# First attention of a two-layer transformer kernel: staging of keys and queries for groups 1 to 3 on GpSimd, and the key copies of two chunks on ScalarE

## The chip, the cores and the metric

One core of one Trainium2 chip. The metric is the device time of one execution in microseconds; lower is better. The median of three executions of the kernel before is 1631.74 us. Engines are TensorE (PE, with PEld for its weight loads), VectorE (DVE), ScalarE (ACT), GpSimd (POOL) and SyncE (SP), which issues the transfers.

## The reference

`x` has 2048 tokens of 128 features, all in float32. Four residual blocks follow each other, each behind a layer norm. Only the first is touched.

```python
def _L0_attn_ref(x, w_qkv, w_proj, q_norm_w, k_norm_w):
    # 16 heads of 8 features, one sequence of 2048 tokens
    qkv = x @ w_qkv.T
    q, k, v = ...
    q, k = _rms_norm(q, q_norm_w), _rms_norm(k, k_norm_w)
    q, k = _rope(q, k, cos, sin)
    attn = jnp.einsum('bhqd,bhkd->bhqk', q, k) * scale
    attn = jnp.where(causal, -jnp.inf, attn)
    out = jnp.einsum('bhqk,bhkd->bhqd', jax.nn.softmax(attn, axis=-1), v)
    return out @ w_proj.T
...
x = x + _L0_attn_ref(_layernorm(x), ...)   # causal attention, RMS norm and rotary embedding on q and k
x = x + _L0_ffn_ref(_layernorm(x), ...)    # product in the frequency domain, folded to one matrix
x = x + _L1_attn_ref(_layernorm(x), ...)   # linear attention
x = x + _L1_ffn_ref(_layernorm(x), ...)    # second softmax attention over gated experts, 8 heads
```

## The kernel before, in words

The tokens lie in 16 tiles of 128, four tiles to a chunk of 512. The first attention works in four **groups** of four heads (`GH`), and in a group by chunks of queries; `BLOCKS0` gives the order of the blocks (group, chunk): group 0's last chunk comes behind (1, 0) and (1, 1).

Each product of queries and keys is a matmul in fp32r whose operands carry a high and a low part. So the rotated keys of a group are **staged**: `stage_keys` (line 1349) writes into `stagek`, per head 32 columns, a rounded copy in two places (1351, 1352) and the remainder (1353), for all 16 tiles in one instruction each. `stage_queries` (1356) does the same for queries (1359 to 1362), with a memset of the column that will hold the maximum. Its target `queries(g)` is `stageq` for groups 0 and 2 and `xnT` for 1 and 3. TensorE then transposes one chunk at a time into PSUM (`chunk_transposes`, line 729): steps `k` for keys, `q` for queries and `q2` for queries with their maximum. A key chunk is copied from PSUM to `kM` head by head, since each head occupies 32 partitions of its own: ScalarE does heads 0 and 1 (line 1083) and VectorE heads 2 and 3 (line 1393) for chunks in `K_SHARED`; for the others ScalarE does all four. ScalarE copies queries to `qT` (1087).

A block has two passes. First come the maxima (step `max`): TensorE multiplies a query tile with keys (line 773, masks by 777), VectorE reduces over the keys (1406, or 1403 with the mask added); step `m` (1414, 1415) writes the negated maximum into the staged queries. Later come the scores again (step `S`, 792 and 795), ScalarE's exponential (1102), and the product with the values (step `V`, 807) into the bank `ACC`. Steps `O` and `F` (1110, 729, 1423, 1425) bring the output back and divide.

**Order.** `preparation0` lists transposes and maxima with costs, `paced` gives each a place, and `merge` weaves them with the scores and products to one list `SEQ0`. Every engine walks `SEQ0` in order and does its own part of each step, so an engine's queue is fixed and a step that waits holds up all behind it. The results of `k`, `q`, `q2`, `max` and `F` pass through a ring of three PSUM banks, 4, 5 and 7 (`RING0`): `take` lets TensorE write a bank only once the user three turns earlier has been read out; for a key chunk that is both ScalarE's and VectorE's copies (`wait_keys`, 709).

Group 0 is normed, rotated and staged by VectorE in two halves before `SEQ0` begins. For heads 4 to 15 the work is shared: ScalarE squares (1094), GpSimd sums (1705 to 1707), ScalarE takes the root (1113, with two table loads around), VectorE the reciprocals at step `("rest", 1)` (1346), and **GpSimd norms and rotates** (`norm_and_rotate`, 596; lines 601 to 616), then clears half of `kM1` (1716). At each step `stagek` GpSimd copies the group's values into `stagev` (1723), for groups 2 and 3 behind a wait for the last V product of the group two earlier. VectorE's own part of that step, for groups 1 to 3, waits for the rotation (`s_roped`) and for the previous group's last key transposes, and stages the keys; at step `stageq` it stages the queries.

The second attention (from about 640 us on) and the blocks between are not touched.

## Time and profile before

| | us |
|---|---|
| median of three executions | 1631.74 (1629.95 to 1634.58) |
| the profiled execution, its own time | 1631.0 |
| its span, first to last instruction | 1629.2 |
| TensorE marked busy | 1532.1 (94%) |
| VectorE busy | 1271.5 (78%) |
| ScalarE busy | 948.4 (58%) |
| GpSimd busy | 837.6 (51%) |
| mean granted TensorE clock, share of full speed | 0.985 |

How to read it: times are from one execution, in microseconds from the start of the span. Matmuls are pipelined and their ends are modelled, so a busy TensorE is not TensorE at its peak. The chain of waits follows the last instruction back to what released it, step by step. A timeline line gives start, duration, engine, line and operands; in brackets stands the idle time before it and the instruction that ended it. The granted clock is 1.00 at 2.4 GHz and 0.50 at 1.2 GHz.

### The profile page before, as it was taken

What the parts mean: (1) busy time and instruction counts of PE and PEld (TensorE: products, weight loads), DVE (VectorE), ACT (ScalarE), POOL (GpSimd) and SP (SyncE); (2) the same over time, 40 slices, a digit from 0 to 9 for tenths busy, and PEclk for the clock granted to TensorE, in tenths of its full rate; (3) what the DMA queues carried; (4) which work ended last, traced back from release to release, by engine and by line L of the source; (5) the groups of instructions that cost most, each with busy time, mean ns of one, the idle gap of its engine ahead of it and who ended that gap; (6) DMA issues with size and microseconds to landing.
All of it is one profiled execution on the core that took longest, in us unless ns stands there. A gap on an engine that the chain in (4) does not pass through costs nothing.

```text
span 1629.2 us, 27834 instructions
## 1 busy us (share of the span) xinstructions
PE 1532.1 (94%) x8374; PEld 990.3 (61%) x8374; DVE 1271.5 (78%) x2584; ACT 948.4 (58%) x1602; POOL 837.6 (51%) x949
## 2 busy tenths in 40 slices
PE   6889999999999987779999999999999999999998
PEld 5456655565565566657667566566566566665565
DVE  7898887787678447678788888788888887878765
ACT  5355567757755664355655755655656656556653
POOL 3820000000001125669678788689699699698553
PEclk9899999999999998889999999999999999999999
DMA  2000000000000000000000000000000000000000
GB/s 66 1 1 1 1 1 1 1 2 1 1 1 1 1 13 13 1 13 1 1 13 1 1 13 2 13 1 1 13 1 1 13 1 1 1 1 1 1 7 20
DMA packets 13673, 9.40 MB, mean 6 GB/s; under 512 B 3744, under 2 KB 13536, under 8 KB 13536
## 3 DMA queue, kind: packets, MB, share of 16 engines
q1 hardware_dynamic: 13536, 7.63, 1.7%
q8 instruction: 79, 1.29, 0.3%
q14 instruction: 58, 0.48, 0.1%
HBM read 6.58 MB, written 1.05 MB: 5 GB/s over the span
## 4 chain that ended last, share of the span: by engine, by line
PE 62%; POOL 18%; DVE 11%; issue 5%; ACT 3%; DMA 0%; DVEq 0%; SPq 0%; ACTq 0%; POOLq 0%
PE ps L773 9%; PE ps L990 9%; PE ps L807 8%; PE ps L792 8%; PE ps L957 5%; PE ps L978 4%; POOL gs L1785 4%; PE ps L979 4%; PE ps L729 4%; POOL gsum L1786 3%; POOL z L631 3%; POOL onm L625 3%; POOL h_qk L1787 2%; DVE mxp L1406 2%; DVE den L1636 2%
## 5 line engine op out<-in xcount | busy, mean ns | idle before, releaser
L1263 ACT ACTIVATE pbuf<-ps 128x512 f32<-128x512 f32 x512 | 301.7, 600 | 166.2 <-PE ps L979 162.5
L1102 ACT ACTIVATE pbuf<-ps 128x1024 f32<-128x1024 f32 (+3 forms) x320 | 280.6, 897 | 192.0 <-PE ps L795 101.8
L1406 DVE TENSOR_REDUCE mxp<-ps 128x1 f32<-128x512 f32 (+2 forms) x432 | 280.2, 686 | 68.4 <-PE ps L773 52.6
L1636 DVE TENSOR_TENSOR den<-den,pbuf 128x1024 f32<-128x1024 f32 x224 | 310.5, 1386 | 1.9
L990 PE MATMUL ps<-pbuf,h_v 128*64 128x512 f32 x1024 | 247.9, 605 | 0.0
L773 PE MATMUL ps<-kM,qT 128*128 128x512 f32 (+3 forms) x640 | 231.7, 412 | 14.7 <-ACT kM L1083 7.6
L1588 DVE TENSOR_TENSOR gt<-ps,gate 128x320 f32<-128x320 f32 x384 | 180.8, 483 | 78.5 <-POOL h_v L1795 47.6
L1249 ACT ACTIVATE relu<-ps 128x512 f32<-128x512 f32 x256 | 152.2, 599 | 145.1 <-PE ps L957 113.1
L1609 DVE CUSTOM_DVE_ANT_0 relu<-ps,relu 128x512 f32<-128x512 f32 x256 | 174.4, 684 | 65.5 <-PE ps L957 56.3
L978 PE MATMUL ps<-q1T,k1T 128*128 128x512 f32 x512 | 214.5, 419 | 10.7 <-ACT pbuf L1263 9.2
L979 PE MATMUL ps<-q2T,k2T 65*128 65x512 f32 x512 | 203.4, 397 | 0.0
L792 PE MATMUL ps<-qT,kM 128*128 128x512 f32 (+3 forms) x640 | 199.6, 381 | 0.3 <-ACT qT L1087 0.2
L773 PEld LDWEIGHTS ps<-kM,qT 128*128 128x128 f32 x640 | 113.0, 190 | 131.5 <-DVE mxp L1406 74.3
L1785 POOL TENSOR_TENSOR gs<-gt 128x384 f32<-128x384 f32 x112 | 133.9, 1196 | 35.7 <-DVE gt L1588 35.7
L625 POOL TENSOR_TENSOR onm<-on,topk 128x320 f32<-128x320 f32 x108 | 110.7, 1029 | 78.8 <-DVE on L1650 78.8
L807 PE MATMUL ps<-pbuf,stagev 128*32 128x512 f32 (+3 forms) x1280 | 150.3, 541 | 0.1
L631 POOL TENSOR_TENSOR z<-z,onm 128x320 f32<-128x320 f32 x108 | 141.9, 1319 | 0.0
L792 PEld LDWEIGHTS ps<-qT,kM 128*128 128x128 f32 x640 | 117.9, 190 | 32.3 <-ACT pbuf L1102 18.6
L939 PE MATMUL ps<-wh,xh 128*128 128x320 f32 x384 | 126.4, 329 | 11.0 <-DVE gt L1588 10.1
L990 PEld LDWEIGHTS ps<-pbuf,h_v 128*64 128x64 f32 x1024 | 62.1, 136 | 119.4 <-issue 95.5
L1723 POOL COPY stagev<-qkv 128x512 f32<-128x512 f32 x4 | 2.5, 630 | 246.0 <-PE ps L807 246.0
L978 PEld LDWEIGHTS ps<-q1T,k1T 128*128 128x128 f32 x512 | 97.0, 190 | 41.7 <-ACT pbuf L1263 33.8
(258 smaller groups left out, 2712.5 us busy)
## 6 DMA issues: line engine op xcount, KB each, us to landing
wraw<-in_Wkv SPq DMA_DIRECT2D x16, 160.0 KB, 2.7
wraw<-in_Wq SPq DMA_DIRECT2D x8, 160.0 KB, 2.3
x<-in_x SPq DMA_DIRECT2D x4, 256.0 KB, 3.8
out<-x SPq DMA_DIRECT2D x4, 256.0 KB, 2.3
wqkv<-in_wqkvT SPq DMA_DIRECT2D x1, 192.0 KB, 3.7
masks<-in_masks SPq DMA_DIRECT2D x1, 128.0 KB, 4.7
dft<-in_dft SPq DMA_DIRECT2D x1, 128.0 KB, 2.2
wout<-in_Wo SPq DMA_DIRECT2D x2, 64.0 KB, 2.3
```

The lines of the kernel that those rows point to most:

```text
L631: eng.tensor_tensor(z[:, n], z[:, n], onm[:, i - 1], ALU.add).then_inc(s_z, 1)
L773: mm = pe.matmul(ps[:, bank, w * a:w * (a + 1)], qT[:, g % 2, P * it:P * (it + 1)], kM[g % 2][:, h + a, CH * b:CH * b + w], start=a == 0, ...
L792: mm = pe.matmul(ps[:, b, off:CH], kM[g % 2][:, h, P * jt:P * (jt + 1)], qT[:, g % 2, CH * c + off:CH * (c + 1)], start=True, stop=jt < TP ...
L807: mm = pe.matmul(ps[32 * h:32 * h + 32, ACC, off:CH], stagev[:, g % 2, jt, h, :], pbuf0[:, u % NP0, h % 2, off:CH], start=jt == 0, stop=jt ...
L978: pe.matmul(ps[:, i, :], k1T[h % 2][:, t], q1T[h % 2][:, q], start=True, stop=False)
L979: pe.matmul(ps[:, i, :], k2T[h % 2][0:D1 + 1, t], q2T[h % 2][0:D1 + 1, q], start=False, stop=True).then_inc(s_sc1, 1)
L990: mm = pe.matmul(ps[64 * i:64 * i + 64, ACC, :], h_v[:, h % 2, 2 * m + i, :], pbuf1[:, u % NP1, i, :], start=m == 0, stop=m == M1 - 1, til ...
L1102: nc.scalar.activation(pbuf0[:, u % NP0, :, off:CH], ps[:, b:b + 2, off:CH], ACT.Exp, scale=float(D0) ** -0.5).then_inc(s_exp, 1)
L1263: nc.scalar.activation(pbuf1[:, u % NP1, i, :], ps[:, i, :], ACT.Exp, scale=float(D1) ** -0.5).then_inc(s_exp1, 1)
L1406: v.tensor_reduce(mxp[:, i, h:h + n, b], sc.rearrange("p (h k) -> p h k", h=n), AX.X, ALU.max).then_inc(s_read0d, 1)
L1636: v.tensor_tensor(dn, dn, w, ALU.add).then_inc(s_den1, 1)
L1785: link(g_.tensor_tensor(gs[:], t[:, :, 0:2, :], t[:, :, 2:4, :], ALU.add))
```

## The change

`stage_keys` and `stage_queries` move out of VectorE's program and take an engine as argument. VectorE calls them for group 0 as before. For groups 1 to 3 GpSimd calls them, with the same instructions: the keys right behind its copy of the values in step `stagek`, the queries in step `stageq`. GpSimd's wait for the previous group's last key transposes stands behind its copy of the values; the wait for the rotation goes, since the rotation stands ahead of the staging on the same queue. The pairs (0, 2) and (0, 3) leave `K_SHARED`, so ScalarE copies all four heads of these two key chunks and VectorE none.

```diff
--- before.py
+++ after.py
@@ -186,7 +186,7 @@
     return seq
 
 
-K_SHARED = ((0, 2), (0, 3), (1, 0), (1, 1), (1, 2), (1, 3), (2, 0), (2, 1), (3, 0), (3, 1))
+K_SHARED = ((1, 0), (1, 1), (1, 2), (1, 3), (2, 0), (2, 1), (3, 0), (3, 1))
 K_BY_DVE = {step: i + 1 for i, step in enumerate(K_SHARED)}
 
 
@@ -629,6 +629,20 @@
                 n = TPC * c + i - 1
                 queue.wait_ge(s_onm, TPC * mc + i)
                 eng.tensor_tensor(z[:, n], z[:, n], onm[:, i - 1], ALU.add).then_inc(s_z, 1)
+
+        def stage_keys(eng, order_after, g, tiles):
+            gk = qkv[:, tiles, D + 32 * g:D + 32 * (g + 1)].rearrange("p n (h d) -> p n h d", d=D0)
+            eng.tensor_copy(stagek[:, tiles, :, D0:2 * D0].bitcast(F32R), gk)
+            order_after(eng.tensor_copy(stagek[:, tiles, :, 0:D0].bitcast(F32R), gk))
+            return eng.tensor_tensor(stagek[:, tiles, :, 2 * D0:3 * D0], gk, stagek[:, tiles, :, 0:D0], ALU.subtract)
+
+        def stage_queries(eng, order_after, g, tiles):
+            gq = qkv[:, tiles, 32 * g:32 * (g + 1)].rearrange("p n (h d) -> p n h d", d=D0)
+            to = queries(g)
+            eng.tensor_copy(to[:, tiles, :, 2 * D0:3 * D0].bitcast(F32R), gq)
+            eng.tensor_copy(to[:, tiles, :, 0:D0].bitcast(F32R), gq)
+            order_after(eng.memset(to[:, tiles, :, 24:32 if g == 1 else 25], 0.0))
+            return eng.tensor_tensor(to[:, tiles, :, D0:2 * D0], gq, to[:, tiles, :, 0:D0], ALU.subtract)
 
         block = ctx.enter_context(nc.Block())
 
@@ -1346,42 +1360,18 @@
                     ins = v.reciprocal(m, m)
                 return ins
 
-            def stage_keys(g, tiles):
-                gk = qkv[:, tiles, D + 32 * g:D + 32 * (g + 1)].rearrange("p n (h d) -> p n h d", d=D0)
-                v.tensor_copy(stagek[:, tiles, :, D0:2 * D0].bitcast(F32R), gk)
-                link(v.tensor_copy(stagek[:, tiles, :, 0:D0].bitcast(F32R), gk))
-                v.tensor_tensor(stagek[:, tiles, :, 2 * D0:3 * D0], gk, stagek[:, tiles, :, 0:D0],
-                                ALU.subtract).then_inc(s_stagek, 1)
-
-            def stage_queries(g, tiles):
-                gq = qkv[:, tiles, 32 * g:32 * (g + 1)].rearrange("p n (h d) -> p n h d", d=D0)
-                to = queries(g)
-                v.tensor_copy(to[:, tiles, :, 2 * D0:3 * D0].bitcast(F32R), gq)
-                v.tensor_copy(to[:, tiles, :, 0:D0].bitcast(F32R), gq)
-                link(v.memset(to[:, tiles, :, 24:32 if g == 1 else 25], 0.0))
-                v.tensor_tensor(to[:, tiles, :, D0:2 * D0], gq, to[:, tiles, :, 0:D0],
-                                ALU.subtract).then_inc(s_stageq, 1)
-
             dve.wait_ge(s_pconst, 1)
             for k, tiles in enumerate(halves):
                 dve.wait_ge(s_qkvev, NT // 2 * (k + 1))
                 squares(first, tiles)
                 link(roots(first, tiles, k + 1))
                 link(norm_and_rotate(v, link, first, tiles))
-                stage_keys(0, tiles)
-                stage_queries(0, tiles)
+                stage_keys(v, link, 0, tiles).then_inc(s_stagek, 1)
+                stage_queries(v, link, 0, tiles).then_inc(s_stageq, 1)
 
             for step in SEQ0:
                 kind = step[0]
-                if kind == "stagek" and step[1]:
-                    dve.wait_ge(s_roped, 1)
-                    wait_turn(dve, ring0, ("k", step[1] - 1, NC - 1))
-                    stage_keys(step[1], slice(0, NT))
-                elif kind == "stageq" and step[1]:
-                    if step[1] >= 2:
-                        wait_turn(dve, ring0, ("q2", step[1] - 2, NC - 1))
-                    stage_queries(step[1], slice(0, NT))
-                elif kind == "k" and step[1:] in K_BY_DVE:
+                if kind == "k" and step[1:] in K_BY_DVE:
                     _, g, c = step
                     wait_turn(dve, ring0, step)
                     if g >= 2:
@@ -1722,6 +1712,14 @@
                     gv = qkv[:, :, 2 * D + 32 * g:2 * D + 32 * (g + 1)].rearrange("p n (h d) -> p n h d", d=D0)
                     g_.tensor_copy(stagev[:, g % 2, :, :, 0:D0], gv).then_inc(s_stagev, 1)
                     pool.wait_ge(s_stagev, g + 1)
+                    if g:
+                        wait_turn(pool, ring0, ("k", g - 1, NC - 1))
+                        stage_keys(g_, link, g, slice(0, NT)).then_inc(s_stagek, 1)
+                elif step[0] == "stageq" and step[1]:
+                    g = step[1]
+                    if g >= 2:
+                        wait_turn(pool, ring0, ("q2", g - 2, NC - 1))
+                    stage_queries(g_, link, g, slice(0, NT)).then_inc(s_stageq, 1)
                 elif step == ("F", NG - 1, NC - 1):
                     pool.wait_ge(s_sc, 2 * N0)
                     g_.memset(sq2[:].bitcast(F32), 0.0)
```

Three places in the queues. Line numbers of the changed file differ: 1351 to 1353 are 635 to 637, 1359 to 1362 are 642 to 645, 1083 is 1097, 1393 is 1383, 1406 is 1396, 1403 is 1393, 1723 is 1713 and 1716 is 1706.

GpSimd, from the end of the rotation; `stagek` are staged keys, `xnT` group 1's staged queries. Before:

```order
L615 TENSOR_TENSOR qkv<-qkv,tmp 128x16x12x4
L616 TENSOR_TENSOR qkv<-qkv,tmp 128x16x12x4
L1716 MEMSET kM 128x4096
L1723 COPY stagev<-qkv 128x64x8 x3
L1695 TENSOR_SCALAR rstd<-meanvar 128x4
```

and now:

```order
L615 TENSOR_TENSOR qkv<-qkv,tmp 128x16x12x4
L616 TENSOR_TENSOR qkv<-qkv,tmp 128x16x12x4
L1706 MEMSET kM 128x4096
L1713 COPY stagev<-qkv 128x64x8
L635 CAST stagek<-qkv 128x64x8
L636 CAST stagek<-qkv 128x64x8
L637 TENSOR_TENSOR stagek<-qkv,stagek 128x64x8
L642 CAST xnT<-qkv 128x64x8
L643 CAST xnT<-qkv 128x64x8
L644 MEMSET xnT 128x64x8
L645 TENSOR_TENSOR xnT<-qkv,xnT 128x64x8
L1713 COPY stagev<-qkv 128x64x8
```

Seven instructions of group 1 stand between the first and the second copy of the values, and seven each behind the second and the third.

VectorE, around the start of group 1's staging; the `ISA` rows are maxima with the mask. Before:

```order
L1403 ISA ps,mxp<-ps,maskb 128x384
L1403 ISA mxp 128x1
L1351 CAST stagek<-qkv 128x64x8
L1352 CAST stagek<-qkv 128x64x8
L1353 TENSOR_TENSOR stagek<-qkv,stagek 128x64x8
L1403 ISA ps,mxp<-ps,maskb 128x384
L1403 ISA mxp 128x1
L1403 ISA ps,mxp<-ps,maskb 128x384
L1403 ISA mxp 128x1
L1393 CAST kM<-ps 32x512 x2
L1406 TENSOR_REDUCE mxp<-ps 128x1 x3
L1359 CAST xnT<-qkv 128x64x8
```

and now:

```order
L1393 ISA ps,mxp<-ps,maskb 128x384
L1393 ISA mxp 128x1
L1393 ISA ps,mxp<-ps,maskb 128x384
L1393 ISA mxp 128x1
L1393 ISA ps,mxp<-ps,maskb 128x384
L1393 ISA mxp 128x1
L1383 CAST kM<-ps 32x512 x2
L1396 TENSOR_REDUCE mxp<-ps 128x1 x3
L1413 RECIPROCAL rden<-ps 128x16
L1415 TENSOR_TENSOR xn<-ps,rden 128x4x32
```

The staging of keys and of queries is gone, and the casts to `kM` follow the maxima directly.

ScalarE, at chunk (0, 2) and then (0, 3); `pbuf` is an exponential. Before:

```order
L1102 ACTIVATE pbuf<-ps 128x1024
L1083 ACTIVATE kM<-ps 32x512 x2
L1113 ACT_TABLE_LOAD
L1113 ACTIVATE ms<-ms,eps 128x32x12
L1116 ACT_TABLE_LOAD
L1116 ACTIVATE stdp<-stdp 128x16
L1102 ACTIVATE pbuf<-ps 128x1024
L1083 ACTIVATE kM<-ps 32x512 x2
```

and now:

```order
L1116 ACTIVATE pbuf<-ps 128x1024
L1097 ACTIVATE kM<-ps 32x512 x4
L1127 ACT_TABLE_LOAD
L1127 ACTIVATE ms<-ms,eps 128x32x12
L1130 ACT_TABLE_LOAD
L1130 ACTIVATE stdp<-stdp 128x16
L1116 ACTIVATE pbuf<-ps 128x1024
L1097 ACTIVATE kM<-ps 32x512 x4
```

Each of the two copies is four activations long, and the root of `ms` with its table loads stands behind the first.

## Rows read from the trace of the kernel before

**Rows 1.** The page, part 1: busy time of each engine and share of the span.
```profile
PE 1532.1 (94%) x8374; PEld 990.3 (61%) x8374; DVE 1271.5 (78%) x2584; ACT 948.4 (58%) x1602; POOL 837.6 (51%) x949
```

**Rows 2.** Windows: stretch, length, busy us of each engine, then granted clock.
```profile
55.80:59.20 3.40, 0.52 (x2) 0.19 (x1) 3.33 (x6) 1.58 (x3) 1.94 (x1) 0.99 0.00 0
59.20:65.80 6.60, 6.46 (x16) 4.40 (x17) 6.16 (x15) 0.81 (x1) 6.52 (x3) 0.50 0.01 2
...
72.40:76.20 3.80, 3.70 (x17) 2.44 (x18) 2.66 (x5) 0.98 (x2) 3.72 (x4) 0.55 0.00 0
92.30:94.60 2.30, 0.05 (x1) 0.00 (x0) 2.27 (x4) 1.20 (x2) 1.19 (x2) 1.00 0.00 0
94.60:100.60 6.00, 5.92 (x35) 2.90 (x35) 5.84 (x13) 3.22 (x4) 0.00 (x0) 1.00 0.00 0
...
120.00:250.00 130.00, 129.85 (x795) 78.31 (x794) 111.73 (x209) 77.18 (x93) 0.00 (x0) 1.00 0.01 1
300.00:380.00 80.00, 80.00 (x503) 49.24 (x500) 66.22 (x132) 47.13 (x58) 0.61 (x1) 1.00 0.01 1
```

**Rows 3.** Chain of waits, 100 to 480 us, shares by line.
```profile
by line: PE ps L773 33.2%; PE ps L807 26.2%; PE ps L792 25.5%; PE ps L729 5.1%; PE ps L795 3.6%; ACT kM L1083 2.9%; issue 1.7%; PE ps L777 1.4%; DVE xnT L1362 0.2%; ACT pbuf L1102 0.1%; DVE xnT L1361 0.1%; DVE xn L1425 0.1%; DVE rden L1423 
```

**Rows 4.** VectorE's timeline: start, us, instruction, idle before it and its releaser.
```profile
49.60 1.40 DVE L1393 CAST kM<-ps 32x512 fp32r<-32x512 f32 x2
51.03 3.68 DVE L1406 TENSOR_REDUCE mxp<-ps 128x1 f32<-128x512 f32 x6
54.63 2.55 DVE L1346 RECIPROCAL ms<-ms 128x192 f32<-128x192 f32 x2
```

**Rows 5.** ScalarE's timeline: two copies of key heads, and four.
```profile
49.84 1.17 ACT L1083 ACTIVATE kM<-ps 32x512 fp32r<-32x512 f32 x2
...
274.17 2.37 ACT L1083 ACTIVATE kM<-ps 32x512 fp32r<-32x512 f32 x4
```

**Rows 6.** TensorE's timeline.
```profile
51.10 0.47 PE L773 MATMUL ps<-kM,qT 128*128 128x512 f32 x1 [0.53 <-ACT kM L1083]
...
94.62 0.66 PE L729 MATMUL ps<-ident,stagek 128*128 128x128 f32 x4 [2.27 <-DVE stagek L1353]
...
101.53 0.63 PE L729 MATMUL ps<-ident,xnT 128*128 128x128 f32 x4 [0.85 <-DVE xn L1425]
```

**Rows 7.** GpSimd's timeline, from the first memsets to group 3's values.
```profile
16.19 0.53 POOL L1678 MEMSET stageq<- 128x512 f32 x1 [8.45 <-DVE ndft L1330]
...
57.27 2.85 POOL L601 TENSOR_TENSOR qkv<-qkv,ms 128x1536 f32<-128x1536 f32 x1 [7.39 <-DVE ms L1346]
...
89.30 3.52 POOL L1716 MEMSET kM<- 128x4096 f32 x1
92.88 0.68 POOL L1723 COPY stagev<-qkv 128x512 f32<-128x512 f32 x1
250.06 0.61 POOL L1723 COPY stagev<-qkv 128x512 f32<-128x512 f32 x1 [156.50 <-PE ps L807]
340.14 0.61 POOL L1723 COPY stagev<-qkv 128x512 f32<-128x512 f32 x1 [89.47 <-PE ps L807]
```

**Rows 8.** GpSimd: durations of line 1754, and line 1802 among the groups by form.
```profile
L1754 POOL TENSOR_TENSOR xl<-xnT,xh x4: 1270/1271/1281, 627.2 to 643.0; 128x512 fp32r<-128x512 f32 x4
...
L1802 POOL TENSOR_TENSOR kd<-k1T 128x512 fp32r<-128x512 f32 x16 | 26.3, 1643 | 0.0
```

**Rows 9.** VectorE: line 1351 (min/median/max ns), and the end of group 1's keys.
```profile
L1351 DVE CAST stagek<-qkv x5: 293/418/2217, 27.0 to 379.1; 128x512 fp32r<-128x512 f32 x3, 128x256 fp32r<-128x256 f32 x2
...
93.87 0.69 DVE L1353 TENSOR_TENSOR stagek<-qkv,stagek 128x512 f32<-128x512 f32 x1
```

**Rows 10.** TensorE's timeline: group 2's first key and query transposes.
```profile
256.51 0.60 PE L729 MATMUL ps<-ident,stagek 128*128 128x128 f32 x4
...
262.84 0.60 PE L729 MATMUL ps<-ident,stageq 128*128 128x128 f32 x4
```

## The prediction

> **What bounds the kernel now.** I read the views from the coarse to the fine. The page comes first: TensorE is marked busy for 94% of the span [rows 1]. That is an average over stages with different limits, so the first attention is read by windows [rows 2]. The reader is to see two regimes there. From 120 to 250 us and from 300 to 380 us TensorE is busy for 129.85 of 130 us and for 80.00 of 80. Before 102 us it has holes: 0.52 us of work in the 3.4 us from 55.8, and 0.05 in the 2.3 us from 92.3. The chain of waits says the same of 100 to 480 us: PE 33.2 + 26.2 + 25.5% on three lines, and VectorE's lines have 0.1 or 0.2% each [rows 3]. So VectorE, though busy for 111.73 of those 130 us, ends no wait there. What counts is when TensorE leaves the early stretch; every microsecond that it leaves later or earlier is carried to the end.
>
> The hole at 92.3 us is the one that this change touches. TensorE's queue reaches the transposes of group 1's first key chunk and stands still for 2.27 us until VectorE's `stagek` is written [rows 6]. VectorE starts that staging at 90.88 us; its first cast takes 2217 ns, against a median of 418 over the five executions of the line [rows 9], because GpSimd's 3.52 us memset at 89.30 and its copy at 92.88 run at the same time [rows 7].
>
> The Trainium skill says, in "SBUF — State Buffer", section "Who interferes with whom", that VectorE in a two-port mode and GpSimd take one port pair in turn, each for a whole instruction. The trace agrees, with 2217 against 418 ns; by that rule staging on GpSimd alone, with VectorE reading PSUM only, is not slowed, and the sum below would stand as it is.
>
> **Part 1: ScalarE copies all four heads of (0, 2) and (0, 3).** VectorE loses 2 x 2 casts, 1.40 us each pair [rows 4]. ScalarE gains two activations each time. Four take 2.37 us where two take 1.17 [rows 5], so the copy of (0, 2), which starts at 49.84, ends at 52.21 instead of 51.01. TensorE's ring has three banks, and its third user after the key transposes waits for that copy: it starts at 51.10 before, released by ScalarE [rows 6], and at 52.3 now, 1.2 later. VectorE works off the two maxima that are already there while it would have cast, and then stands idle. I place the next four: the first is ready at 52.75; the following ones come behind the scores that TensorE issues in between, from 53.7 at 0.61 us each (3.68 us for six, [rows 4]), and end at 55.55. The reciprocals of `ms` start there instead of at 54.63, 0.9 later. Bounds: 1.4 earlier (the pair of casts simply gone) to 1.2 later (the whole wait passed on). I take +0.9, since the same ring wait is in the trace of before and the new one is longer. ScalarE's square root is no limit: two table loads and it stand behind the copy, and it ends at 54.1.
>
> For (0, 3) ScalarE's four copies stand behind an exponential and end at about 56.6 + 2.37 = 59.0, as VectorE's pair does now at 59.2; VectorE is then some 0.4 us ahead. That buys nothing, since the next thing that TensorE lacks is GpSimd's.
>
> **Part 2: group 1's staging.** The rotation starts when the reciprocals end: at 57.27 before [rows 7], at 58.2 now. From there GpSimd runs without an idle gap to the end of the copy of the values, 92.88 + 0.68 = 93.56, now 94.5. Behind it come two casts of 128x512 and a subtraction. A copy of this shape takes 0.61 us [rows 7]; the subtraction of 128x512 with fp32r output takes 1270 to 1281 ns [rows 8]. Keys: 0.61 + 0.61 + 0.08 for the link + 1.27 = 2.6, so `stagek` is there at 97.1 where VectorE had it at 94.57 (93.87 + 0.69 [rows 9]). Bounds for the 2.6: 2.2 from a subtraction at the 1.86 ns per element of L601 (2.85 us for 1536 elements), and 4.1 from casts twice as long with the 1643 ns that `kd`, also fp32r, needs beside VectorE [rows 8]. I take 2.6, since nothing of VectorE's reads SBUF twice there.
>
> So TensorE's stand ends 2.5 us later. Queued behind that wait are all scores and V products, on TensorE's one queue; ScalarE's exponentials wait with them. Against it stands what VectorE no longer does. From the key transposes to group 1's first query transposes TensorE has 6.00 us of the trace, 5.92 of them busy [rows 2], and then waits 0.85 more, with VectorE's query staging and the reading of F behind it [rows 6]. This wait of 0.9 goes: VectorE casts to 99.3, does three maxima to 101.2 and F to 101.7. GpSimd's queries take 0.61 + 0.61 + 0.53 (a memset of 128x512, [rows 7]) + 0.1 + 1.27 = 3.1 and are ready at 100.2. TensorE gets there at 97.15 + 6.00 = 103.15, against 101.53. That is **+1.6 us** so far.
>
> **Part 3: the clock.** Before, the hole from 55.8 to 59.2, with 0.52 us of work, is followed by 6.6 us at a granted clock of 0.50 (1.2 GHz), and a later hole by 3.8 us at 0.55; the hole of 2.3 us at 92.3 is followed by 1.00 (2.4 GHz) [rows 2]. The new hole starts when TensorE is done, some 0.4 us earlier than the 92.3 of before, and lasts to 97.15: over 5 us of nothing, longer than the one that was followed by half clock. TensorE is back to back behind it, so half a low stretch is lost: 1.9 (of 3.8) to 3.3 us (of 6.6). I take **+2.3**, nearer to the short one, since the work behind is dense. If the clock stays, it is 0.
>
> "TensorE: Matmul & The Clock Gate", section "What's actually happening", of the Trainium skill puts it as "the default state is throttled, and activity releases the throttle". The rows at 59.2 us agree; by this rule the second term is paid, and without it the sum would end at +1.6.
>
> **Part 4: groups 2 and 3.** VectorE loses some 1.5 us of keys and 1.6 to 1.9 of queries each time. Nothing on the chain waits for them: 0. The new GpSimd steps stand behind the wait for the V products, released at 250.06 and 340.14 [rows 7]. Group 2's keys are then ready at 250.67 + 2.6 = 253.3 and its queries at 256.4; TensorE asks at 256.51 and 262.84 [rows 10]. Group 3's are ready at 347, some 35 us ahead of their use. The cover is 3 and 6 us; a GpSimd that ran at half the speed would use up the first. ScalarE's copies and all of the second attention stay as they are.
>
> **Sum.** +1.6 + 2.3 = +3.9 us on the profiled execution's own 1631.0 (span 1629.2), so 1634.9. The median of the runs shown, 1631.74, lies 0.7 above that execution, which gives 1635.6. A measurement of this kernel can tell about 0.3%, 4.9 us, from no change.
>
> **The rivals.**
> - *The clock holds.* The hole is later but TensorE keeps 2.4 GHz, as it did behind the hole at 92.3. Against it is the length. +1.6: 1633.3.
> - *The handover is on time.* The reciprocals are not late, or even 1.4 us earlier, because VectorE is free of the casts. Keys are then ready at 96.2 or 94.8, TensorE at the queries at 102.2 or 100.8: +0.7 to -0.8, so 1630.9 to 1632.4. For it is that VectorE is busy nearly throughout; against it the ring wait at 51.10.
> - *GpSimd is slow.* It needs 4.1 instead of 2.6 us for the keys: +5.4, so 1637.1. For it is `kd`'s 1643 ns; against it are the copies' 0.61.
> - *VectorE was the limit after all* (the other side, faster). Between 49 and 101 us it sheds 2.8 us of casts, 3.6 of keys and some 1.9 of queries, and later 2 x 3.4. If TensorE's marked busy time hides waits for VectorE's maxima, so that each freed microsecond is one of time, that is 8.3 to 15 us: 1617 to 1623. It decides if more than half of this counts and the keys' lateness takes no more than 2.5 back. Against it are windows of 80.00 in 80 and a chain with nothing of VectorE.
>
> **How the numbers follow.** Forecast 0.50, clock holds 0.20, on time 0.15, GpSimd slow 0.10, faster 0.05. The likeliest gives 1635.6. The range of 8 in 10 reaches from the on-time case at 1630.9 to above the forecast with 3.3 for the clock and the slow GpSimd together (+1.6 + 3.3 + 1.5 = 6.4, 1638.1), with 1 us of scatter of the runs: 1630.5 to 1639.0. Slower by over 0.3% (above 1636.6) is a third of the forecast and most of the slow GpSimd: 0.25. Faster by over 0.3% (below 1626.8) is the last rival and a little scatter: 0.06. The rest, 0.69, is within.
>
> **What would show it.** `stagek` of group 1 written by GpSimd at about 97 us, TensorE's transposes released by it, and a granted clock of about 0.5 behind them; the wait at 51.10 moved to 52.3; the rotation starting at 58.2; group 2's and 3's transposes waiting for nobody. The forecast is wrong if the rotation starts before 57.3, if the hole behind 92 us ends before 96, or if windows beyond 120 us become shorter than before.

## The result, and the profile after

| | before | after |
|---|---|---|
| median, us | 1631.46 (1629.78 to 1635.58, 9 executions) | 1635.81 (1635.08 to 1638.62, 9 executions) |
| ratio, 95% interval | | 1.0022 (1.0014 to 1.0031) |
| span of the profiled execution | 1629.2 | 1633.5 |
| mean granted TensorE clock | 0.985 | 0.982 |

The change makes the kernel 0.22% slower: 3.6 us by the ratio (2.3 to 5.1), 4.35 by the medians. That is below the 0.3% that a measurement was said to tell from no change, but its interval leaves out zero. The forecast was 1635.6.

First the page of the changed kernel, part 1, in the form of [rows 1]:

```profile
PE 1536.0 (94%) x8374; PEld 992.0 (61%) x8374; DVE 1258.8 (77%) x2559; ACT 951.0 (58%) x1606; POOL 852.6 (52%) x970
```

VectorE has 12.7 us less to do and GpSimd 15.0 more, so the work did move, and it bought no time. Then the windows, with the columns of [rows 2]: the stretch around the first copy of four heads, the hole before group 1's keys, two stretches behind it, and the dense stretches.

```profile
48.00:54.30 6.30, 5.53 (x19) 4.07 (x18) 3.36 (x5) 5.29 (x8) 2.65 (x1) 0.57 0.00 1
95.90:99.00 3.10, 0.02 (x1) 0.00 (x0) 0.56 (x3) 1.18 (x2) 2.95 (x5) 0.81 0.00 0
99.00:104.20 5.20, 5.19 (x17) 2.62 (x18) 3.10 (x5) 1.17 (x2) 2.80 (x4) 0.50 0.00 0
104.20:107.10 2.90, 2.90 (x19) 1.59 (x18) 1.94 (x5) 2.05 (x2) 0.00 (x0) 0.93 0.00 0
120.00:250.00 130.00, 129.85 (x800) 78.36 (x799) 110.71 (x214) 77.27 (x95) 0.00 (x0) 1.00 0.00 1
300.00:380.00 80.00, 79.81 (x501) 48.47 (x499) 65.56 (x125) 46.42 (x57) 5.62 (x8) 1.00 0.00 1
```

TensorE is busy for 129.85 of 130 us, as before. In 300 to 380 us there is 79.81 where 80.00 stood: 0.19 us of idle time that the kernel before did not have, with 5.62 us of GpSimd in the window instead of 0.61. In the third row the granted clock is 0.50 (1.2 GHz), where it was 1.00 (2.4 GHz) behind the hole before.

TensorE's timeline, against [rows 6]:

```profile
54.30 0.50 PE L787 MATMUL ps<-kM,qT 128*128 128x512 f32 x1 [0.77 <-ACT kM L1097]
...
99.01 1.12 PE L743 MATMUL ps<-ident,stagek 128*128 128x128 f32 x4 [3.08 <-POOL stagek L637]
...
107.10 0.66 PE L743 MATMUL ps<-ident,xnT 128*128 128x128 f32 x4
...
352.79 0.63 PE L743 MATMUL ps<-ident,oT 128*128 128x128 f32 x4 [0.19 <-DVE mxp L1396]
```

The releaser of the key transposes is now GpSimd's subtraction (637), and the query transposes wait for nobody. GpSimd's timeline, against [rows 7]:

```profile
60.19 5.68 POOL L601 TENSOR_TENSOR qkv<-qkv,ms 128x1536 f32<-128x1536 f32 x2 [9.54 <-DVE ms L1360]
...
92.19 3.52 POOL L1706 MEMSET kM<- 128x4096 f32 x1
95.77 0.61 POOL L1713 COPY stagev<-qkv 128x512 f32<-128x512 f32 x1
96.45 0.61 POOL L635 CAST stagek<-qkv 128x512 fp32r<-128x512 f32 x1
97.01 0.61 POOL L636 CAST stagek<-qkv 128x512 fp32r<-128x512 f32 x1
97.70 1.25 POOL L637 TENSOR_TENSOR stagek<-qkv,stagek 128x512 f32<-128x512 f32 x1
...
350.14 1.29 POOL L645 TENSOR_TENSOR xnT<-qkv,xnT 128x512 f32<-128x512 f32 x1
```

Keys take 96.45 to 98.95, that is 2.5 us. What the reader is to see besides is what stands ahead of them: a memset of 3.52 us that group 1's keys don't need, and the copy of the values.

The chain of waits, 100 to 480 us, against [rows 3]:

```profile
by line: PE ps L787 32.7%; PE ps L821 26.4%; PE ps L806 25.1%; PE ps L743 5.2%; PE ps L809 3.5%; ACT kM L1097 2.9%; issue 1.8%; PE ps L791 1.4%; DVE mxp L1396 0.3%; DVE ps L1393 0.2%; DVE stageq L1405 0.2%; ACT pbuf L1116 0.1%; DVE mx L1404
```

TensorE still carries it. But `DVE mxp`, `DVE ps` and `DVE stageq` have joined with 0.3, 0.2 and 0.2%, although VectorE has less to do. The 0.19 us of the two views above is one such place.

**Where the time came from.** The moments below are from one profiled execution each. "Rotation" is the start of GpSimd's line 601, "keys" and "queries" are TensorE's first transposes of group 1, "values" is GpSimd's copy for group 3, and "behind" is GpSimd's first write of `rstd` behind the attention (`TENSOR_SCALAR`, line 1695 before, 1685 after).

| us | rotation | keys | queries | values | behind |
|---|---|---|---|---|---|
| before | 57.27 | 94.62 | 101.53 | 340.14 | 491.56 |
| after | 60.19 | 99.01 | 107.10 | 345.58 | 497.38 |
| later by | 2.92 | 4.39 | 5.57 | 5.44 | 5.82 |

So 2.92 us come about before the rotation (not all of it by the change, as e1 and e2 show below), 1.47 between rotation and keys, 1.18 between keys and queries, nothing in the 238 us that follow, and 0.38 behind group 3's values. The spans differ by only 4.3: from "behind" to the end of the span, where all kernels of this study run the same code, the twelve profiles take 1136.1 (the change) to 1141.2 us (f2). A span alone is therefore no evidence for a term of a microsecond; I use the stretches above, and the ratios of many executions.

### The profile page after: what moved, and what is told of

The parts are those of the page before. It is cut to its first block, busy times and chain, and to the rows that moved or that the text cites. A ratio compares the mean times of both kernels' runs of the same rounds, so it can differ in the third digit from the quotient of the medians.

```text
span 1633.5 us, 27736 instructions
## 1 busy us (share of the span) xinstructions
PE 1536.0 (94%) x8374; PEld 992.0 (61%) x8374; DVE 1258.8 (77%) x2559; ACT 951.0 (58%) x1606; POOL 852.6 (52%) x970
## 3 DMA queue, kind: packets, MB, share of 16 engines
q8 instruction: 79, 1.29, 0.3%
## 4 chain that ended last, share of the span: by engine, by line
PE 61%; POOL 20%; DVE 10%; issue 5%; ACT 4%; DMA 0%; DVEq 0%; SPq 0%; ACTq 0%; POOLq 0%
PE ps L1004 9%; PE ps L787 9%; PE ps L821 8%; PE ps L806 8%; PE ps L971 5%; PE ps L992 4%; POOL gs L1783 4%; PE ps L743 4%; PE ps L993 4%; POOL gsum L1784 3%; POOL z L631 3%; POOL onm L625 3%; POOL h_qk L1785 2%; DVE den L1626 2%; DVE gt L1578 1%
## 5 line engine op out<-in xcount | busy, mean ns | idle before, releaser
L992 PEld LDWEIGHTS ps<-q1T,k1T 128*128 128x128 f32 x512 | 97.0, 190 | 41.6 <-ACT pbuf L1277 33.6
```

The costliest lines, as they stand in the source:

```text
L992: pe.matmul(ps[:, i, :], k1T[h % 2][:, t], q1T[h % 2][:, q], start=True, stop=False)
```

## The experiments

In the table "copies" is what the copies of (0, 2) and (0, 3) by ScalarE alone cost the rotation (0.9 to 1.2, see e2; the table takes 0.9 throughout); the next three columns are the trace's stretches, and "sum" adds their differences to before's.

| kernel | copies | rotation to keys | keys to queries | values to behind | sum | measured, us (95%) |
|---|---|---|---|---|---|---|
| before | 0 | 37.35 | 6.91 | 151.42 | | |
| the change | +0.9 | 38.82 | 8.09 | 151.80 | +3.9 | +3.6 (2.3 to 5.1) |
| e1, staging alone | 0 | 38.84 | 6.87 | 151.85 | +1.9 | +1.5 (-0.2 to 3.3) |
| e2, copies alone | +0.9 | 37.36 | 7.90 | 151.44 | +1.9 | +2.0 (0.5 to 3.4) |
| e3, groups 2 and 3 alone | 0 | 37.30 | 6.92 | 151.84 | +0.4 | +1.1 (-0.3 to 2.4) |
| e4, keys of 1 on VectorE | 0 | 37.65 | 7.25 | 151.85 | +1.1 | -1.0 (-2.3 to 0.5) |
| f1, the change, hole filled | +0.9 | 38.87 | 5.66 | 151.82 | +1.6 | +0.5 (-0.8 to 2.0) |
| f2, before, hole filled | 0 | 37.34 | 6.92 | 151.36 | -0.1 | 0.0 (-1.6 to 1.6) |
| g1, keys first | +0.9 | 34.67 | 7.06 | 151.84 | -1.2 | -3.1 (-4.4 to -1.6) |
| g2, keys first, shared copies | 0 | 34.96 | 5.91 | 151.85 | -3.0 | -3.9 (-5.5 to -2.1) |
| h2, g2 again | 0 | 34.83 | 5.91 | 151.80 | -3.1 | -2.6 (-3.9 to -1.1) |
| h1, g2, groups 2 and 3 on VectorE | 0 | 34.93 | 5.90 | 151.33 | -3.5 | -2.9 (-4.4 to -1.5) |

"Measured" is the ratio to the kernel before, of 9 to 12 executions each, times 1632 us. "Sum" rests on one execution each, so it holds what the clock did in that execution.

The two parts add up: e1 and e2 have +1.5 and +2.0, the change +3.6. The copies, which the change took off VectorE to relieve it, cost about as much as the staging, as far as the intervals tell.

### e1: the staging alone

The change with `K_SHARED` as it was:

```diff
-K_SHARED = ((1, 0), (1, 1), (1, 2), (1, 3), (2, 0), (2, 1), (3, 0), (3, 1))
+K_SHARED = ((0, 2), (0, 3), (1, 0), (1, 1), (1, 2), (1, 3), (2, 0), (2, 1), (3, 0), (3, 1))
```

> The change without its second part: GpSimd stages groups 1 to 3, but VectorE keeps its half of the key copies of (0, 2) and (0, 3). My theory (the time is lost at the handover of group 1's keys, and the rotation starts late because ScalarE copies alone): rotation starts at about 57.3 us as before, stagek of group 1 is ready at 96.1, TensorE stands 4 us instead of 2.3, its first query transposes come 0.7 us later than before; +0.7 if the clock holds behind the hole, +2.5 to +3 if it falls, so about 1632 to 1634.5. Rival A (the copies by ScalarE are the whole cost): as before or faster, 1631 or less. Rival B (VectorE was the limit): 1620 to 1625.

Measured: 1634.57 us against 1632.52, ratio 1.0009 (0.9999 to 1.002). TensorE's stand before the keys, and the windows of it and of what follows:

```profile
98.55 1.11 PE L743 MATMUL ps<-ident,stagek 128*128 128x128 f32 x4 [5.21 <-POOL stagek L637]
```

```profile
93.34:98.55 5.21, 0.00 (x0) 0.00 (x1) 0.53 (x3) 1.16 (x2) 5.00 (x6) 0.95 0.00 0
98.55:105.42 6.87, 6.87 (x35) 3.43 (x36) 4.95 (x9) 3.23 (x4) 2.79 (x4) 0.79 0.00 0
```

The hole is 5.21 us, where this run was expected to have 4 and the prediction's third part said over 5; the clock behind it is 0.79 over 6.87 us: it fell, for part of the stretch. The rotation starts at 59.71, not at the expected 57.3 (see the account of the prediction), and from there on the keys are 1.5 us later. The interval of -0.2 to +3.3 us holds both expected outcomes, +0.7 with the clock kept and +2.5 to +3 with it lost, so the time alone doesn't tell them apart. It leaves no room for a VectorE that was the limit. The chain of waits of 88 to 100 us says what that stretch consists of:

```profile
by line: POOL qkv L616 30.1%; POOL kM L1706 29.3%; POOL qkv L615 15.1%; POOL stagek L637 10.5%; PE ps L743 9.3%; POOL stagev L1713 5.2%; POOL stagek L635 5.1%; POOL stagek L636 4.8%; PE ps L787 3.5%; issue 2.2%; POOLq L518 0.1%
```

Of these 12 us the memset (`kM`, 1706) has 29.3%, more than the three staging lines together (20.4%). This is the row that led to g1 and g2.

### e2: the copies alone

The kernel before with one line changed:

```diff
-K_SHARED = ((0, 2), (0, 3), (1, 0), (1, 1), (1, 2), (1, 3), (2, 0), (2, 1), (3, 0), (3, 1))
+K_SHARED = ((1, 0), (1, 1), (1, 2), (1, 3), (2, 0), (2, 1), (3, 0), (3, 1))
```

> The change's second part alone: ScalarE copies all heads of (0, 2) and (0, 3), VectorE stages all groups. My theory: rotation starts 0.9 us or more later than 57.3, VectorE's staging of group 1 waits for it and ends about 1 us later, so +0.5 to +1.5 us, 1632 to 1633. Rival A (these copies are the whole cost): +4, 1635.5. Rival B (VectorE was the limit, it has 2.8 us less to do): 1629 or less.

Measured: 1633.66 us against 1632.52, ratio 1.0012 (1.0003 to 1.0021): slower. ScalarE, TensorE and GpSimd in its timeline:

```profile
49.83 2.39 ACT L1083 ACTIVATE kM<-ps 32x512 fp32r<-32x512 f32 x4
...
52.27 0.50 PE L773 MATMUL ps<-kM,qT 128*128 128x512 f32 x1 [0.77 <-ACT kM L1083]
...
58.16 5.66 POOL L601 TENSOR_TENSOR qkv<-qkv,ms 128x1536 f32<-128x1536 f32 x2 [8.55 <-DVE ms L1346]
```

The ring wait ends at 52.27 (forecast 52.3) and the rotation starts at 58.16 (forecast 58.2). That the numbers meet so exactly is in part luck: this execution was 0.26 us ahead at 46 us, and its granted clock from 48 to 54 us is 0.72, where the kernel before had 1.00. The clean comparison is g1 (below), which has the same copies and a clock of 1.00 there. Measured from TensorE's second query transposes of group 0, first the kernel before, then g1 (the ring wait of before, 51.10, and its rotation, 57.27, are in [rows 6, 7]):

```profile
46.34 0.63 PE L729 MATMUL ps<-ident,stageq 128*128 128x128 f32 x4 [1.11 <-DVE stageq L1415]
```

```profile
46.07 0.63 PE L743 MATMUL ps<-ident,stageq 128*128 128x128 f32 x4 [1.33 <-DVE stageq L1405]
...
51.99 0.50 PE L787 MATMUL ps<-kM,qT 128*128 128x512 f32 x1 [1.70 <-ACT kM L1097]
...
57.89 5.67 POOL L601 TENSOR_TENSOR qkv<-qkv,ms 128x1536 f32<-128x1536 f32 x2 [8.28 <-DVE ms L1360]
```

The ring wait ends 5.92 instead of 4.76 us behind that point, 1.2 later, and the rotation starts 11.82 instead of 10.93 behind it, 0.9 later (1.2 in e2). That carries Part 1.

The hole of e2 is 5.31 us, and in its windows

```profile
90.21:95.50 5.29, 0.01 (x1) 0.00 (x0) 5.26 (x4) 1.17 (x2) 4.19 (x2) 0.71 0.00 0
95.50:100.00 4.50, 4.48 (x17) 2.22 (x18) 3.54 (x8) 1.18 (x2) 0.00 (x0) 0.58 0.00 0
```

the clock is 0.58 behind it. The keys being 0.9 later explains only a part of a hole that is 3.0 us longer than before's. The rest is that TensorE comes to the keys at 90.21 instead of 92.35, and most of that is the earlier fall of the clock in before's profile, at 72 us [rows 2]. These windows (stretch, length, TensorE's busy time, granted clock, DMA share and GB/s) show two stretches of the change, then one of e4:

```profile
75.00:80.00 5.00, 5.00 (x23) 0.50 0.00 0
80.00:85.00 5.00, 5.00 (x22) 0.59 0.00 0
```

```profile
75.00:80.00 5.00, 4.74 (x27) 1.00 0.00 0
```

Between 70 and 85 us some executions run for a while at half clock and some do not. Counted from the start of the rotation, TensorE is done with all that stands ahead of the keys, and the keys are there, so many us later:

| profile | copies | granted clock 70 to 75, 75 to 80, 80 to 85 us | TensorE done | keys | hole |
|---|---|---|---|---|---|
| e1 | shared | 1.00, 1.00, 1.00 | 33.6 | 38.8 | 5.2 |
| e4 | shared | 1.00, 1.00, 1.00 | 33.6 | 37.7 | 4.0 |
| before | shared | 0.78, 0.88, 1.00 | 35.1 | 37.4 | 2.3 |
| e3 | shared | 0.99, 0.67, 1.00 | 35.1 | 37.3 | 2.2 |
| e2 | ScalarE alone | 1.00, 1.00, 1.00 | 32.1 | 37.4 | 5.3 |
| g1 | ScalarE alone | 1.00, 1.00, 1.00 | 32.1 | 34.7 | 2.6 |
| the change | ScalarE alone | 0.89, 0.50, 0.59 | 35.7 | 38.8 | 3.1 |

So the length of the hole is settled by two things, when the keys come and whether TensorE was slowed on its way to them. With the same copies and the same keys on VectorE as the kernel before, e4 has a hole of 4.0 us; the 2.3 of before is the length in an execution whose clock had fallen at 72 us. The copies themselves bring TensorE some 0.4 us sooner (90.21 against e4's 90.62). Whether the 1.0 us of clock that e2 lost comes from its copies or from that chance, one execution doesn't tell.

### e3: groups 2 and 3 alone

The change, with group 1 left to VectorE and the copies shared:

```diff
+                if kind == "stagek" and step[1] in (1,):
+                    dve.wait_ge(s_roped, 1)
+                    wait_turn(dve, ring0, ("k", step[1] - 1, NC - 1))
+                    stage_keys(v, link, step[1], slice(0, NT)).then_inc(s_stagek, 1)
...
-                    if g:
+                    if g and g not in (1,):
```

> Only groups 2 and 3 are staged by GpSimd; group 1's staging and all key copies are as before. My theory: no change, 1631.5, and TensorE's transposes of groups 2 and 3 wait for nobody. Rival B (VectorE was the limit): 3 to 7 us faster, VectorE sheds 2 x 3.4 us. Rival C (GpSimd's staging behind the V products is late at groups 2 and 3, and part of the +4.3 is lost there): +1 to +2.

Measured: 1633.9 us against 1632.52, ratio 1.0007 (0.9998 to 1.0015). Taking 6.8 us of work (the prediction's 2 x 3.4) off VectorE there gains nothing (0.3 us at most, by the interval); the time alone would also allow the +1 to +2 of the expected rival C, which the trace puts at 0.4. From the values of group 2 to those of group 3 it is 90.0 us (251.81 to 341.83), as in the kernel before (250.06 to 340.14, 90.1). What it costs shows in VectorE's timeline behind group 3's queries, first the kernel before, then e3:

```profile
345.31 0.18 DVE L1415 TENSOR_SCALAR stageq<-mx 128x16 fp32r<-128x16 f32 x1
345.39 2.48 DVE L1406 TENSOR_REDUCE mxp<-ps 128x1 f32<-128x512 f32 x4
```

```profile
347.06 0.67 DVE L1411 TENSOR_SCALAR stageq<-mx 128x16 fp32r<-128x16 f32 x1
347.63 2.47 DVE L1402 TENSOR_REDUCE mxp<-ps 128x1 f32<-128x512 f32 x4
```

The write of 16 negated maxima takes 0.67 instead of 0.18 us, and the reductions behind it are later by that; TensorE, through the ring, then stands for 0.19 us. The stretch as a whole is 0.4 us longer; where its other 0.2 arise isn't shown. In the changed kernel the same instruction starts at 350.81 and takes 0.65:

```profile
350.81 0.65 DVE L1405 TENSOR_SCALAR stageq<-mx 128x16 fp32r<-128x16 f32 x1
351.37 2.47 DVE L1396 TENSOR_REDUCE mxp<-ps 128x1 f32<-128x512 f32 x4
```

It ends at 351.46; GpSimd's subtraction, 1.29 us from 350.14, ends at 351.43. So the small write stood still until GpSimd was through.

The Trainium skill's "SBUF — State Buffer", section "Who interferes with whom", names `tensor_scalar` among the operations that can take the port pair shared with GpSimd, and says that the one that comes second is blocked for the whole of the other's instruction. The trace agrees, with 351.46 against 351.43.

### e4: group 1's keys back on VectorE

The change with group 1's keys (not its queries) on VectorE, and the copies shared; the edit is e3's with these tests, VectorE's and GpSimd's (lines of e3 against lines of e4):

```diff
-                elif kind == "stageq" and step[1] in (1,):
+                elif kind == "stageq" and step[1] in ():
...
-                elif step[0] == "stageq" and step[1] and step[1] not in (1,):
+                elif step[0] == "stageq" and step[1] and step[1] not in ():
```

> VectorE stages only the keys of group 1; group 1's queries and groups 2 and 3 are GpSimd's; key copies as before. My theory: keys at 94.6 us as before, queries ready at 96.7 on GpSimd, TensorE's 0.85 us wait at the first query transposes goes: -0.9 us, 1630.6. Rival C (GpSimd's staging itself disturbs others): +1 or more. Rival B: 1622 to 1626.

Measured: 1632.22 us against 1632.52, ratio 0.9994 (0.9986 to 1.0003). VectorE and GpSimd in its timeline:

```profile
89.15 3.69 DVE L635 CAST stagek<-qkv 128x512 fp32r<-128x512 f32 x1
92.76 0.82 DVE L636 CAST stagek<-qkv 128x512 fp32r<-128x512 f32 x1
93.62 0.98 DVE L637 TENSOR_TENSOR stagek<-qkv,stagek 128x512 f32<-128x512 f32 x1
```

```profile
89.05 3.51 POOL L1712 MEMSET kM<- 128x4096 f32 x1
92.62 0.68 POOL L1719 COPY stagev<-qkv 128x512 f32<-128x512 f32 x1
93.37 0.69 POOL L642 CAST xnT<-qkv 128x512 fp32r<-128x512 f32 x1
94.01 1.07 POOL L643 CAST xnT<-qkv 128x512 fp32r<-128x512 f32 x1
```

VectorE has the same work up to here as before, but in this execution both TensorE and VectorE are sooner: it reaches its first cast at 89.15 instead of 90.88, just behind the start of the memset (89.05). It needs 3.69 us for what takes 418 ns by the median of [rows 9]: it gets to the end of the memset at 92.56 and no further. So an earlier VectorE brings no earlier keys, since the wait ends with GpSimd's memset either way; the keys are there at 94.60, as before at 94.56. The expected gain from the 0.85 us wait that goes was used up in this execution, by the clock behind its hole:

```profile
94.65 0.66 PE L743 MATMUL ps<-ident,stagek 128*128 128x128 f32 x4 [4.03 <-DVE stagek L637]
```

```profile
94.65:101.90 7.25, 7.25 (x36) 3.56 (x36) 6.04 (x13) 3.23 (x4) 2.15 (x3) 0.76 0.00 0
```

The trace's sum of +1.1 and the measured -1.0 disagree by more than the interval. One execution is one draw of that clock, and whether it holds in most executions of e4 stays open.

### f1 and f2: the hole filled

To the change (f1) and to the kernel before (f2) matmuls are added that nobody needs, ahead of TensorE's wait for group 1's keys: 28 in f1, 16 in f2. They go to the ring bank that this step takes anyway and are overwritten.

```diff
+                    if (g, c) == (1, 0):
+                        b = take(ring0, step)
+                        for _ in range(28):
+                            pe.transpose(ps[:, b, 0:P], ident[:], ident[:])
```

> The changed kernel with 28 small transposes of the identity on TensorE, into the bank that group 1's first key transposes take, ahead of their wait for the staged keys (about 3 us of work in the hole). Theory (part of the loss is the half clock behind the hole): group 1's keys arrive as late as in the changed kernel, but TensorE needs 6.0 us from the first key to the first query transposes instead of 8.1, so 1.5 to 2 us below the changed kernel, about +1.7 to the kernel before, 1633.5. Rival (the clock phase there costs nothing in the mean, the whole loss is lateness): as the changed kernel, +3.5 or more.

> The kernel before with 16 of the same small transposes ahead of the same wait. Theory: its hole of 2.3 us is not followed by half clock in the profiled execution, so no change, 0 to -0.5 us. Rival (that execution was lucky and the clock falls there in others): -1 or more.

Measured: f1 1633.83 us against 1633.19, ratio 1.0003 (0.9995 to 1.0012); f2 1633.36, ratio 1.0000 (0.999 to 1.001). Window by window, f1:

```profile
95.30:97.94 2.64, 0.05 (x1) 0.00 (x0) 0.00 (x0) 0.00 (x0) 2.49 (x5) 1.00 0.00 0
97.94:103.60 5.66, 5.66 (x35) 2.87 (x35) 4.85 (x9) 3.23 (x4) 2.82 (x4) 1.00 0.00 0
```

TensorE was done with its other work at 92.13 and would have stood for 5.8 us:

```profile
92.13 3.22 PE L772 MATMUL ps<-ident 128*128 128x128 f32 x28
```

Its idle time is 2.6 us, where e1 and e2 have 5.2 and 5.3, the clock behind it stays at 1.00, and keys to queries takes 5.66 us where the change has 8.09. The keys themselves are as late as in the change, 38.87 us behind the rotation. So 1.9 per mille, 3 us (the two intervals allow 1 to 5), come back from work that only keeps TensorE going, and similar work gives the kernel before nothing (-1.6 to +1.6 us). This separates the clock from the lateness: +2.4 us is the clock, in the profile of the change. It doesn't show that the clock of the kernel before never falls there. In f2 TensorE was done at 90.47 and the keys came at 94.35, so its profile would have had 3.9 us of idle time without the added matmuls; e4, which had 4.03, lost clock behind them.

### g1 and g2: keys first

The chain in e1 pointed to the memset. `kM1` is needed by chunk, when group 1's keys are copied, and not before the staging. Both kernels put group 1's keys right behind the rotation, then one chunk of the memset, the queries, the other three chunks, and last the values. g1 is the change with this; g2 has the shared copies as well. The part of the edit that makes the order:

```diff
-                    g_.memset(kM1[:, 0:2, :].bitcast(F32), 0.0).then_inc(s_pconst, 1)
-                    pool.wait_ge(s_pconst, 2)
+                    wait_turn(pool, ring0, ("k", 0, NC - 1))
+                    stage_keys(g_, link, 1, slice(0, NT)).then_inc(s_stagek, 1)
+                    g_.memset(kM1[:, 0:2, 0:CH].bitcast(F32), 0.0).then_inc(s_pconst, 1)
+                    stage_queries(g_, link, 1, slice(0, NT)).then_inc(s_stageq, 1)
+                    for c in range(1, NC):
+                        g_.memset(kM1[:, 0:2, CH * c:CH * (c + 1)].bitcast(F32), 0.0).then_inc(s_pconst, 1)
+                    pool.wait_ge(s_pconst, 1 + NC)
...
```

The lines left out make ScalarE and VectorE wait for `kM1` by chunk (`2 + c`) and take group 1 out of GpSimd's steps `stagek` and `stageq`.

> The changed kernel with GpSimd's work behind the rotation in another order: group 1's keys at once, then the clearing of kM1 in four pieces by chunk with the queries behind the first piece, and the values last. Theory (the loss is the lateness of group 1's keys, with 3.5 us of memset and 0.7 us of values ahead of them): with the rotation started at 58.2 keys are ready at 92.8, the first query transposes come at 98.8 against 101.5 of before, clock holds, 0.4 us are lost at group 3: -2.3 us to before, 1629.3. Rival (staging on GpSimd costs as such): no better than +1.

> The same new order on GpSimd, with VectorE keeping its half of the key copies of (0, 2) and (0, 3). Theory: rotation starts at 57.3, keys are ready at 91.8, before TensorE asks at 92.3, so there is no hole; first query transposes at 98.3, -3.2, and +0.4 at group 3: -2.8 us, 1628.8, 0.5 to 1 us below the version with ScalarE's copies alone. Rival (what limits between 49 and 92 us is VectorE, so its freed copies count once the keys are early): this one is slower than the version with ScalarE's copies alone.

Measured: g1 1629.33 us, ratio 0.9981 (0.9973 to 0.999); g2 1629.18, ratio 0.9976 (0.9966 to 0.9987), against 1633.19. Both are faster than both kernels, somewhat more than expected (-2.3 and -2.8 us), though within the intervals. TensorE in g2, and its windows:

```profile
92.32 0.60 PE L743 MATMUL ps<-ident,stagek 128*128 128x128 f32 x4
```

```profile
88.00:92.32 4.32, 4.16 (x20) 2.18 (x20) 3.59 (x9) 1.64 (x2) 4.17 (x5) 1.00 0.02 4
92.32:98.23 5.91, 5.73 (x36) 2.87 (x35) 5.55 (x13) 4.42 (x6) 5.83 (x8) 1.00 0.00 0
```

No bracket stands behind the transposes: the hole is gone, and so is what the clock cost. The keys are 2.4 us nearer to the rotation than before (34.96 against 37.35), and keys to queries takes 5.91. In g1 TensorE comes early, as in e2, at a clock of 1.00 from 70 to 85 us, and has a hole, which was not expected:

```profile
89.95:92.56 2.61, 0.00 (x1) 0.00 (x1) 0.54 (x3) 1.16 (x2) 2.48 (x4) 0.99 0.00 0
92.56:96.00 3.44, 3.44 (x14) 1.34 (x14) 2.08 (x3) 1.18 (x2) 3.36 (x5) 0.51 0.00 0
```

This hole is as short as f1's (2.64 us, 1.00 behind it), yet half clock follows for 3.4 us. The two medians differ by only 0.15 us, so the copies' cost is not visible in the time once the keys are early; the intervals would allow 2 to 3 us, and the stretches of the two profiles differ by 1.8.

One rival is left untested here: the new order without the move. Before, VectorE's first cast started at 90.88 and lost 1.8 us beside the memset. An estimate from [rows 9] and e4's lines: two unhindered casts of 0.42 us and a subtraction of 0.69 would have the keys at 92.4, about when TensorE was done (92.35), if only the memset and the copy of the values were held back. So how much of g2's gain needs GpSimd to stage the keys, and how much is the order alone, isn't shown.

### h1 and h2: groups 2 and 3 back on VectorE

h2 is g2 run again beside h1; h1 is g2 with VectorE staging groups 2 and 3:

```diff
+                if kind == "stagek" and step[1] >= 2:
+                    wait_turn(dve, ring0, ("k", step[1] - 1, NC - 1))
+                    stage_keys(v, link, step[1], slice(0, NT)).then_inc(s_stagek, 1)
...
```

> The new order on GpSimd with VectorE's half of all key copies, and groups 2 and 3 staged by VectorE again; only group 1 is GpSimd's. Theory (GpSimd's staging of group 3 holds up VectorE's write of the maxima for 0.5 us, and TensorE behind it for 0.4): that write takes 0.18 us again, from group 3's copy of the values to the first deviation after the attention it is 151.4 us instead of 151.8, and the kernel is 0.4 us below the one with all staging on GpSimd, about -4.4 to before. Rival (VectorE needs the relief at groups 2 and 3): slower than that one by 1 or more.

> The version with the new order, VectorE's half of the key copies and all of groups 1 to 3 staged by GpSimd, once more beside the one above: -3 to -4.5 us to before.

Measured: h1 1627.56 us, ratio 0.9982 (0.9973 to 0.9991); h2 1629.02, ratio 0.9984 (0.9976 to 0.9993), against 1631.84. Both gains, -2.9 and -2.6 us, are smaller than expected (-4.4, and -3 to -4.5), and for g2's kernel the first measurement, -3.9, was the larger one. In h1 the small write is back at its own time,

```profile
342.11 0.18 DVE L1411 TENSOR_SCALAR stageq<-mx 128x16 fp32r<-128x16 f32 x1
```

and its last stretch in the table is 151.33 us, with the other kernels that leave group 3 to VectorE (151.36 to 151.44) and against 151.80 to 151.85 in all that give it to GpSimd. The stretch shows that GpSimd's staging of groups 2 and 3 costs 0.4 to 0.5 us; the ratios of h1 and h2, 0.0002 apart, are too wide to show it in the time.

## Why the prediction was right, and where it was not

**The likeliest case came in.** The forecast was +3.9 us and 1635.6; the stretches of the trace add up to +3.9, the ratio gives +3.6, and the median is 1635.81. That the sum agrees to 0.1 us is luck in part. The term that was put at nothing measured +0.4, and the stretch from keys to queries, without the clock, gave 1.25 us back (6.91 against f1's 5.66) and not 0.9; the two misses cancel. The clock's share changes from execution to execution. The terms one by one:

- *Ring wait and rotation, +0.9: right.* g1 shows 1.2 and 0.9 us at an undisturbed clock, e2 1.4 and 1.2. That the copy of (0, 3) buys nothing was right in sign, since e2 is slower. The changed kernel's own rotation starts at 60.19, 2 us later than forecast. e1 tells why this is no part of the change: it issues the same instructions as before up to there, and its rotation starts at 59.71, 2.4 later. Of these, 1.0 us is there already at TensorE's second query transposes (47.31 against 46.34), and 1.5 arises between there and the rotation, with a granted clock from 48 to 54 us of 0.53 (the change 0.55, before 1.00). The early clock differs between executions of the same code, and the profile of the change met a slow one.
- *GpSimd's keys, 2.6 us: right* (2.5). Casts of 0.61 and subtractions of 1.25 to 1.29 came out as the copy and the subtraction of [rows 7, 8] said; the `kd` rival with casts twice as long did not come in. TensorE's keys are later by 1.47 from the rotation on, forecast 1.6.
- *The 0.85 us wait at the queries: right.* It is gone, and the queries are staged at 101.9, 5 us ahead.
- *The clock, +2.3: right in kind and size, in this trace.* 5.2 us at 0.50 follow the hole, and keys to queries takes 8.09 against 5.66 with the hole filled, +2.4. f1 shows the cause, since its edit only fills idle time. The condition "a hole of over 5 us" was true in e1 and e2 (5.21, 5.31) and not in the change's profile: 3.08, since there TensorE had been at half clock between 75 and 85 us (0.50 and 0.59) and came late itself. So the term held while the step that led to it did not in that execution. The prediction took before's 2.3 us as the length that the hole has in that kernel; e4, with the keys as early, has 4.0. And the clock is not a fixed price: e1 lost 0.9 to 1.2 us by it behind a longer hole.
- *Groups 2 and 3, 0: wrong by 0.4 us.* The relief of VectorE was worth 0, as said. But the sentence "nothing on the chain waits for them" looked only at who waits for the staging, not at who is held up by its running. GpSimd's subtraction for group 3 holds VectorE's write of 128x16 elements for 0.5 us, and 0.19 us of idle time of TensorE is behind it. The rule on the port pair was in the prediction, used to argue that GpSimd isn't slowed, and never turned round. In the trace of before the sign was there: the same line 1415 once took 1211 ns, at 70.33 us beside the rotation, against a median of 184.

**The rivals.** *The clock holds* and *GpSimd is slow* are refuted by the windows and by 0.61 us. *On time* fails with e2 and g1. *VectorE was the limit* (the faster side) fails most clearly: e2 frees VectorE ahead of the rotation and is slower, and e3 frees it behind group 1 and is not faster; and in e4's profile, where VectorE happened to come to the keys early, it waited for the memset. g1 and g2 do become faster, but by what stands ahead of the keys on GpSimd, which no rival named: I took the order of GpSimd's queue as given, though it holds 3.52 + 0.61 us ahead of the one result that TensorE lacks.

**What stays open:** e4's gain against its trace, how much the new order would give with VectorE staging the keys, how often the clock falls in each kernel, and why the clock fell behind g1's hole of 2.61 us and not behind f1's of 2.64.

## What to carry to other kernels

When a step moves to another engine, look at what stands ahead of it in that engine's queue before you price the step: here 4.1 us of work that could wait stood before 2.5 us that could not, and turning them round was worth more than the whole change cost (g1, with the same copies, -3.1 us instead of +3.6). Price a hole on TensorE as its length plus what the clock may take behind it, don't take its length from one execution, and test that by filling the hole with matmuls nobody needs. And ask of every instruction put on GpSimd which small instruction of VectorE it will run beside.

## What was not expected of the hardware

- A write of 128x16 elements by VectorE, 0.18 us in the median, takes 0.65 to 0.67 us beside a GpSimd subtraction of 1.29 us, and at most 1.66 in the changed kernel (1.21 before), during the rotation.
- A GpSimd memset, which reads nothing, holds VectorE's cast of 128x512 for its whole 3.5 us: 3.69 us in e4, 2.2 in the kernel before, against 0.42.
- The granted clock behind a hole does not follow from the hole's length: 2.3 us (before), 2.0 (f2) and 2.6 (f1) were followed by 1.00, but g1's 2.6 by 0.51 over 3.4 us, 3.1 (the change) by 0.50 over 5.2, 4.0 (e4) by 0.76 over 7.3, 5.2 (e1) by 0.79 over 6.9 and 5.3 (e2) by 0.58 over 4.5.
- With the same instructions the granted clock of 48 to 54 us was 1.00 in the profile of before and 0.53 in e1's, and the rotation started 1.5 us later against the transposes at 46 to 47 us. In the same way 70 to 85 us was at 1.00 throughout in e4 and partly at half clock in before and e3, and TensorE came to the keys 1.5 us sooner in e4, counted from the rotation.
